# The second layer norm moved from the attention steps into the routed expert steps

### What is the reference?

```python
xn = layernorm(x)
out = attention(xn) + xn
norm2 = gamma * (out - mean(out)) / sqrt(var(out) + 1e-8) + beta
result = x + norm2 + experts(xn) + shared_expert(xn)
```

### What was edited?

The second layer norm leaves the attention phase: the tail of a step now ends when the heads are divided by their sums, and that quotient is stored in `part_dram`. In the routed steps a pair of steps takes up one batch. In the even step of a pair the quotient, `xn` and `x` are loaded. In the odd step GpSimd adds quotient and `xn`; VectorE takes the mean, and in one operation subtracts it and multiplies by gamma; ScalarE squares and sums; VectorE forms the variance, GpSimd its root, and VectorE the reciprocal deviation. In the next pair's even step ScalarE scales the rows and GpSimd adds `x + beta`. For the first 8 batches GpSimd also adds the result into `acc`, which until now holds the shared expert's output alone; for the others it is stored in `part_dram` and loaded again in the last 8 steps. The rows' buffers are those from which rows were scattered before and into which results are gathered later.

Out of the attention phase (its operations on GpSimd and ScalarE too, and the loads of `osum` and `res`):

```diff
-            def out_subtract(b):
-                for i in range(NT):
-                    last = vec.tensor_scalar(y[:, i], osum[:, i], sm2[:, 1, i:i + 1], None, ALU.subtract)
-                last.then_inc(a2_ready, 1)
...
-            def out_gamma(b):
-                for i in range(NT):
-                    last = vec.scalar_tensor_tensor(y[:, i], y[:, i], sm2[:, 8, i:i + 1], gamma_b[:], ALU.mult, ALU.mult)
-                last.then_inc(y_scaled, 1)
...
-                        if s == AT_OUT[0]:
-                            out_centre(i - 1)
-                        if s == AT_OUT[1]:
-                            out_subtract(i - 1)
-                        if s == AT_OUT[2]:
-                            out_variance(i - 1)
-                        if s == AT_OUT[3]:
-                            out_scale(i - 1)
-                        if s == AT_OUT[4]:
-                            out_gamma(i - 1)
...
-                    await_(sp, y_done, i)
+                    await_(sp, o_normed, GROUPS * i)
```

Into the routed steps (SyncE, GpSimd, ScalarE, VectorE in this order):

```diff
+            def load_norm(pair):
+                sp.wait_ge(norm_read, pair)
+                for dst, src in ((out_y, part_dram), (out_sum, xn_dram), (out_res, t["x"])):
+                    sp.dma_start(dst, src[pair - 1].rearrange("(t p) c -> p t c", p=P)).then_inc(norm_in, 16)
...
+            def norm_sum(pair):
+                pool.wait_ge(norm_in, 48 * pair)
+                gp.tensor_tensor(out_sum, out_sum, out_y, ALU.add).then_inc(sum_ready, 1)
...
+            def norm_root(pair):
+                pool.wait_ge(v2_ready, pair)
+                gp.tensor_tensor(sm2[:, 3], sm2[:, 2], half[:], ALU.pow).then_inc(s2_ready, 1)
+            def norm_end(pair, home):
+                pool.wait_ge(y_scaled, pair)
+                pool.wait_ge(res_ready, NT * pair)
...
+                gp.tensor_tensor(out_whole, out_y, out_res, ALU.add).then_inc(norm_read, 1)
+                if home == "acc":
+                    pool.wait_ge(norm_read, pair + 1)
+                    at = acc[:, pair - 1]
+                    gp.tensor_tensor(at, at, out_whole, ALU.add).then_inc(norm_acc, 1)
+            def routed_step(n, par, r, begins, ends, home):
+                if par == 1 and begins is not None:
+                    norm_sum(begins)
+                cut_low(r + 2, par, (0, 1))
+                if par == 0 and ends is not None:
+                    norm_end(ends, home)
+                if par == 1 and begins is not None:
+                    norm_beta(begins)
+                    norm_root(begins)
+                cut_low(r + 2, par, range(2, PIECES))
...
                 if k is not None:
                     cut_high(k, par, (0, 1))
+                if par == 0 and ends is not None:
+                    norm_scale(ends)
+                if par == 1 and begins is not None:
+                    norm_squares(begins)
                 tile(n, par, 1)
...
+            def norm_centre(pair):
+                dve.wait_ge(sum_ready, pair)
+                vec.tensor_reduce(outs[0], out_sum, AX_X, ALU.add).then_inc(out_chain, 1)
+                dve.wait_ge(out_chain, 6 * pair - 5)
+                vec.tensor_scalar(outs[1], outs[0], -1.0 / C, None, ALU.mult).then_inc(mean_ready, 1)
+                dve.wait_ge(mean_ready, pair)
+                for i in range(NT):
+                    last = vec.scalar_tensor_tensor(out_y[:, i], out_sum[:, i], sm2[:, 1, i:i + 1], gamma_b[:],
+                                                    ALU.add, ALU.mult)
+                last.then_inc(centred, 1)
...
                 tile(n, par, 0)
...
                     x_low(n + 1, 1 - par)
+                if begins is not None:
+                    norm_centre(begins)
                 last_result()
+                if begins is not None:
+                    norm_variance(begins)
                 tile(n, par, 1)
+                if begins is not None:
+                    norm_deviation(begins)
                 tile(n, par, 2)
                 tile(n, par, 3)
```

More of the change, by code:

```diff
@@ L91, in attention_phase @@
         zeros = sb("zeros", [P, rows_dram.shape[2] * C // P])
-        gamma_b, beta_b, bv_b = sb("gamma_b", [P, C]), sb("beta_b", [P, C]), sb("bv_b", [P, C])
+        bv_b = sb("bv_b", [P, C])
         rbias_b = sb("rbias_b", [P, E])
@@ L109, in attention_phase @@
         mkT = sb("mkT", [2 * NT, P], BF16)
-        res, osum = sb("res", [P, NT, C]), sb("osum", [P, NT, C])
         xhl = sb("xhl", [P, 2, NC, S], R32)
@@ L127, in attention_phase @@
         y = sb("y", [P, NT, C])
-        junk, vs = sb("junk", [P, NT, C], BF16), sb("vs", [P, NT])
-        sm2 = sb("sm2", [P, 9, NT])
         s_ps = [ps(f"s_ps{i}", [P, S]) for i in range(2)]
@@ L138, in attention_phase @@
          qk_ps, qf_ready, r1_done, b1_done, b2_done, v_ps, v_out, vaug_done, mk_ps, mk_out,
-         mk_stored, s_scored, s_max, st_scored, exp_done, pv_done, ot_copied, o_ps, o_normed, res_in,
-         res_ready, osum_ready, a2_ready, vs_done, v2_ready, s2_ready, y_scaled, y_done, y_stored, chain_ln,
-         chain_neg, chain_out, chain_norm, chain_quot, q_ready, normed) = [sem(n) for n in (
+         mk_stored, s_scored, s_max, st_scored, exp_done, pv_done, ot_copied, o_ps, o_normed,
+         y_stored, chain_ln, chain_neg, chain_norm, chain_quot, q_ready, normed) = [sem(n) for n in (
              "w_in rows_in consts consts_dve w_cut rw_ps rw_cut setup_sem bcol_ps bcol_ok pads x_in a_ready "
@@ L144, in attention_phase @@
              "qf_ready r1_done b1_done b2_done v_ps v_out vaug_done mk_ps mk_out mk_stored s_scored s_max "
-             "st_scored exp_done pv_done ot_copied o_ps o_normed res_in res_ready osum_ready a2_ready vs_done "
-             "v2_ready s2_ready y_scaled y_done y_stored chain_ln chain_neg chain_out chain_norm chain_quot "
+             "st_scored exp_done pv_done ot_copied o_ps o_normed y_stored chain_ln chain_neg chain_norm chain_quot "
              "q_ready normed").split()]
@@ L184, in attention_phase @@
         AT_RELU = 4
-        AT_OUT_SQUARE = 12
         AT_SQUARE = 9
         AT_NORMALISE = (23, 29, 40, 5)
-        AT_OUT = (9, 10, 13, 15, 16)
         AT_X_LOW = (5, 8)
@@ L234, in _ @@
             load_x(0)
-            for dst, src in ((gamma_b, t["gamma"]), (beta_b, t["beta"]), (bv_b, t["bv"]), (rbias_b, t["rb"])):
+            for dst, src in ((bv_b, t["bv"]), (rbias_b, t["rb"])):
                 sp.dma_start(dst[:], src.rearrange("(a n) -> a n", a=1).to_broadcast([P, src.shape[0]])
@@ L376, in quotient @@
                 gp.tensor_tensor(xn[:], ln_q[:], product, ALU.add).then_inc(normed, 1)
-            await_(pool, rows_in, 16 * 7)
+            await_(pool, rows_in, 16 * 5)
             def body(i, par, tail, attend, maxima, project, norm):
[L381 to L386, removed]
                 if project:
@@ L390, in body @@
                     third(i + 2, 0)
-                if tail:
-                    await_(pool, v2_ready, i)
-                    gp.tensor_tensor(sm2[:, 3], sm2[:, 2], half[:], ALU.pow).then_inc(s2_ready, 1)
                 if project:
@@ L400, in body @@
                     second(i + 2, 2)
[L401 to L404, removed]
                 if project:
@@ L469, in body @@
                         tile_out(i + 2, AT_K.index(s))
[L470 to L474, removed]
                     if s == AT_COPY[0] and attend:
@@ L516, in _ @@
             setup(vec.tensor_tensor(wv[1][:, :, 0:C], wst[:, 2], wv[0][:, :, 0:C].bitcast(F32), ALU.subtract))
-            await_(dve, rows_in, 16 * 7)
+            await_(dve, rows_in, 16 * 5)
             for a in range(2):
@@ L532, in _ @@
             neg_begin, _, neg, neg_end = chain(dve, chain_neg, 2)
-            out_begin, _, out, out_end = chain(dve, chain_out, 7)
             def fold(src16, final, do):
@@ L772, in _ @@
             await_(pe, consts_dve, 1)
-            await_(pe, rows_in, 16 * 7)
+            await_(pe, rows_in, 16 * 5)
             for c in range(NC):
@@ L1007, in ffn_phase @@
         ident = sb("ident", [P, P])
+        gamma_b, beta_b, half = sb("gamma_b", [P, C]), sb("beta_b", [P, C]), sb("exponent", [P, NT])
+        junk, vs = sb("junk", [P, NT, C], BF16), sb("vs", [P, NT])
+        sm2 = sb("sm2", [P, 9, NT])
         gate = sb("gate", [P, 5, TILES])
@@ L1029, in ffn_phase @@
         xt = ps("xt", [P, NC, S])
+        out_y, out_sum, out_res, out_whole = (rows[:, k] for k in range(4))
         places_of = [[rows[:, 0], rows[:, 1]], [rows[:, 2], rows[:, 3]],
@@ L1040, in ffn_phase @@
          y_ready, y_out, y_stored, stored, diff_ready, exp_ready, route_chain, consts, consts_dve,
-         both_ready, ranks_ready, slots_ready, final_chain, final_done) = [sem(n) for n in (
+         both_ready, ranks_ready, slots_ready, final_chain, final_done, params_in, norm_in, sum_ready, res_ready,
+         mean_ready, centred, vs_done, v2_ready, s2_ready, out_chain, y_scaled, norm_read, norm_acc,
+         norm_stored) = [sem(n) for n in (
```

(133 more changed lines are left out.)

### What did one profiled run look like?

How to read it: one execution, slowest core, us unless ns; L and a number is a source line. 1 busy time by engine, 2 the same in 40 slices (tenths; PEclk the granted TensorE clock), 3 DMA queues, 4 the chain that set the end, 5 groups by cost and what they waited for, 6 DMA issues and landing times. The chain is left out here.

```text
span 2309.0 us, 39980 instructions
## 1 busy us (share of the span) xinstructions
PE 1920.9 (83%) x13171; PEld 1385.2 (60%) x13172; DVE 1436.0 (62%) x3064; ACT 1010.9 (44%) x1935; POOL 1098.2 (48%) x880
## 2 busy tenths in 40 slices
PE   0478888797887888889946975999999999998886
PEld 0234544354454444555415864888888888887776
DVE  6588888787887878887736432444444444443675
ACT  0125555454554555555642332455545554453221
POOL 5334554444553534553126774444444444443775
PEclk9679998898998999999977996999999999999898
DMA  1765667476566666657325643454444444442665
GB/s 40 163 126 102 138 141 140 115 136 130 109 137 130 132 114 112 143 126 144 58 73 203 219 153 119 137 160 149 145 136 157 152 143 139 154 155 94 189 201 155
DMA packets 219949, 315.75 MB, mean 137 GB/s; under 512 B 18890, under 2 KB 180308, under 8 KB 213588
## 3 DMA queue, kind: packets, MB, share of 16 engines
q1 hardware_dynamic: 207508, 280.21, 48.6%
q0 software_dynamic: 12288, 33.57, 4.5%
HBM read 204.62 MB, written 109.08 MB: 136 GB/s over the span
## 5 line engine op out<-in xcount | busy, mean ns | idle before, releaser
L424 ACT ACTIVATE pT<-st_ps 128x512 f32<-128x512 f32 (+1 forms) x704 | 385.6, 557 | 484.8 <-PE st_ps L845 441.0
L1505 PE MATMUL gu<-xc,w_up_h 128*128 128x512 f32 x1760 | 555.2, 397 | 43.2 <-DVE hf L1397 21.7
L646 DVE TENSOR_REDUCE mx<-s_ps 128x1 f32<-128x512 f32 (+3 forms) x704 | 435.9, 637 | 133.9 <-PE s_ps L824 84.6
L822 PE MATMUL s_ps<-k_aug,q_aug 97*128 97x512 bf16 (+3 forms) x1024 | 302.1, 328 | 161.1 <-DVE mx L646 143.0
L1505 PEld LDWEIGHTS gu<-xc,w_up_h 128*128 128x128 f32 x1760 | 327.0, 190 | 124.8 <-issue 60.6
L1232 POOL TENSOR_TENSOR w_up_l<-w_raw,w_up_h 128x512 fp32r<-128x512 f32 x164 | 210.0, 1303 | 402.6 <-ACT w_up_h L1278 402.6
L1505 PE MATMUL gu<-xc,w_up_l 128*128 128x512 f32 x880 | 346.0, 393 | 0.0
L822 PEld LDWEIGHTS s_ps<-k_aug,q_aug 97*128 97x128 bf16 x1024 | 104.6, 103 | 349.0 <-DVE mx L646 268.4
L843 PE MATMUL st_ps<-q_aug,k_aug 99*128 99x512 bf16 (+3 forms) x1024 | 292.5, 318 | 11.2 <-ACT pT L424 10.7
L1283 ACT ACTIVATE sil<-gu 128x512 f32<-128x512 f32 x220 | 129.7, 590 | 379.9 <-PE gu L1505 379.6
L1397 DVE TENSOR_TENSOR hf<-sil,gu 128x512 f32<-128x512 f32 x220 | 151.0, 686 | 210.8 <-ACT sil L1283 210.7
(11 more groups left out here) (194 smaller groups left out, 3273.3 us busy)
## 6 DMA issues: line engine op xcount, KB each, us to landing
w_raw<-in_L_ffn_w_dram SPq DMA_DIRECT2D x117, 512.0 KB, 5.3
part_scr<-parts SPq DMA_DIRECT2D x64, 384.0 KB, 4.9
q_aug<-part_scr SPq DMA_DIRECT2D x192, 128.0 KB
k_aug<-part_scr SPq DMA_DIRECT2D x192, 128.0 KB
expert_rows<-zeros SPq DMA_DIRECT2D x32, 640.0 KB, 5.6
xr<-expert_rows SPq DMA_DIRECT2D x39, 512.0 KB, 3.8
expert_results<-yo SPq DMA_DIRECT2D x39, 512.0 KB, 3.3
x_sb<-in_L_attn_x_dram SPq DMA_DIRECT2D x16, 512.0 KB, 6.5
```

What stands on the lines that cost most here:

```text
L424: fn(pT[:, j % 2, h:h + heads, 0:w], unit_view(st_ps[u % 2], heads, w), ACT.Exp).then_inc(exp_done, 1)
L646: vec.tensor_reduce(mx[:, q, h:h + heads], unit_view(s_ps[u % 2], heads, keys), AX_X, ALU.max).then_inc(s_max, 2)
L822: mm(v[:, n], q_aug[par][0:ROWS_S, h0 + n, P * q:P * (q + 1)], k_aug[par][0:ROWS_S, h0 + n, 0:keys], start=True, stop=False)
L1505: last = mm(gu[m % 2][:, a], w_up[wpar][x][:, a, c, P * m:P * (m + 1)], xc[par][:, y, c], start=k == 0, stop=k == 3 * NC - 1)
```

### How fast was the old version?

| | before |
|---|---|
| median of 3 runs | 2308.09 us |
| the profiled execution's own time | 2310.74 us |
| span in the profile | 2309.0 us |
| TensorE (PE) busy | 1920.9 us, 83% |
| VectorE (DVE) busy | 1436.0 us, 62% |
| ScalarE (ACT) busy | 1010.9 us, 44% |
| GpSimd (POOL) busy | 1098.2 us, 48% |

### What happened to the run time?

New time over old: 1.0111, so slower.

| | before | after |
|---|---|---|
| median | 2309.57 us (8 runs) | 2334.78 us (7 runs) |
| lowest to highest | 2306.48 to 2315.52 us | 2329.68 to 2342.59 us |
| span in the profile | 2309.0 us | 2328.6 us |

The kernel is slower by 1.1%: ratio 1.0111, 95% interval 1.0093 to 1.0129. The forecast was 2240 us.

A forecast was written before the change was run, and what follows sets the result against it. Attention steps were taken as TensorE held up in places by VectorE, routed steps as bound by TensorE. 2308 - 85 (72 attention steps, 13 last norm) + 16 (routed steps) = 2239, stated as 2240 us, range 2200 to 2285.

The forecast's parts named there:

- I charge 1 us a norm, 16 us: Routed steps: taking in the norm costs 1 us for each norm, 16 us added in all.
- what is tight: Routed steps: order is tight; rows load only after the norm before ends, low weight cuts come behind the norm's pieces.
- some 5.5 us that fit: Routed steps: a norm adds some 5.5 us on VectorE over two steps; nearly all the norm's work fits.
- The prediction's other side: Routed steps: waits on VectorE and GpSimd delay hidden tiles and weight cuts, 6 us a norm, 2319 us; slower 0.08.
- About 4.5 us a step, 72 us in 16 steps: Attention steps: without VectorE's norm work, TensorE's idle time and part of the half clock return, 72 us saved.
- most of 4 us a step: Attention steps: most of TensorE's 4 us idle time a step around VectorE's norm work comes back.
- The last norm at the end of the attention phase: End of the attention stage: the last batch's norm stood alone, a serial chain of about 13 us that leaves.
- the transfers, GpSimd's and ScalarE's share: Routed steps: a norm adds 4.5 us on ScalarE and some 12 on GpSimd over two steps; nearly all fits.

### Why was the prediction wrong?

**The main cause.** The time was lost in the routed steps: 756.6 us after the change against 676.1 before, for the same matmuls. In every odd step the pieces of the norm stood ahead of hidden tiles 1 and 2 in VectorE's program, and TensorE waited for those tiles, twice for each of the 16 norms, 53.5 us in all. In one such step it stood 1.42 and 1.80 us, and after the second wait ran part of an up product at a granted clock of 0.64 of full speed; such slower matmuls make up 21.9 us of the loss. With VectorE's part of the norm left out, and the other engines' parts and the transfers kept, the routed steps took 679.0 us and the kernel 2257.02 us.

**What made tiles 1 and 2 late.** Three things did, each shown by a run. The rows came late, behind three loads of weights: with the rows loaded first the kernel took 2299.94 us. GpSimd's operations held VectorE's up: with the beta adds moved away from the product with gamma, and nothing else changed, it took 2299.30 us. And five dependent small operations stood between tiles 1 and 2: with one in their place it took 2302.18 us. The first and the third together gave 2271.36 us; rows first and the five operations behind tile 3, with the whole norm computed, gave 2267.75 us.

**"I charge 1 us a norm, 16 us": the step that failed.** It cost 5.0 us a norm, 80.5 us. The prediction named the late rows and the weight cuts as what is tight, but took VectorE's work as some 5.5 us that fit; the operations took 9.0 us (1.22 + 1.24 + 3.56 + 0.15 + 0.17 + 1.07 + 1.20 + 0.17 + 0.18). With GpSimd idle beside them the same ones are about 4.1 us, an estimate that puts 0.17 for the mean, 1.67 for the products and 0.16 for each of the two held ones of the chain, as the runs show them elsewhere. The prediction had itself read, in the attention steps, a cast of 0.43 us that takes 2.17 us while GpSimd adds, and did not ask what GpSimd does beside the norm in the routed ones. And the fit was judged by a share: VectorE was busy for less than half of the routed steps. But its free time there lies in a few places. VectorE's timeline of a routed step before the change:

```profile
1712.10 1.22 DVE L1421 COPY yo<-yp 128x1024 f32<-128x1024 f32 x1 [2.83 <-PE yp L1521]
1715.38 0.69 DVE L1397 TENSOR_TENSOR hf<-sil,gu 128x512 f32<-128x512 f32 x1 [2.05 <-ACT sil L1283]
...
1718.29 0.69 DVE L1397 TENSOR_TENSOR hf<-sil,gu 128x512 f32<-128x512 f32 x1 [0.83 <-ACT sil L1283]
```

It has 2.83 us before it copies a result, 2.05 us after it, and under 1 us at every other place. The mean and the product with gamma, 6.0 us together ahead of tile 1, cost TensorE no wait for that tile where the rows were there in time. The chain, 2.9 us ahead of tile 2 in a place with 0.83, cost one in every kernel that kept it there.

**The prediction's other side had the mechanism.** It said that the norm's waits could delay hidden tiles and weight cuts, 6 us a norm and 2319 us. The tiles were the cause, with 5.0 us a norm. The weight cuts were a small part: TensorE's wait for them was about 0.9 us a norm, and it shows only in the kernels in which tile 2 is in time.

**"About 4.5 us a step, 72 us in 16 steps": too much.** The attention steps gave 42.6 us, 2.7 a step. TensorE's idle time fell by only 12.7 us in all of them (166.7 to 154.0), and the same 7080 matmuls took 29.9 us less at a higher clock (877.63 to 847.70 us busy; granted clock 0.90 to 0.93). The term that was mis-sized is the idle time: most of 4 us a step was expected back, and 0.8 came. TensorE's waits for the row maxima, before and after the change (us in all, times, longest):

```profile
PE s_ps L822 <- DVE mx L646: 143.0, 137, 10.0
PE s_ps L747 <- DVE mx L614: 129.0, 130, 9.6
```

Laid over VectorE's own rows, 23.8 us of the 143.0 fall on the product with gamma and 16.2 on the cast; after the change 1.6 us of these 40.0 are left. So the norm did hold TensorE where the prediction saw it. But the waits as a whole fell by 14.0 us only: beside other operations of VectorE some 12 us came up, and in places where VectorE itself stood some 13. Why, no run tried.

**What held.** The last norm at the end of the attention phase was put at 13 us, and that stretch became 15.8 us shorter. That the transfers, GpSimd's and ScalarE's share fit into the routed steps was right: together they cost 2.9 us.

### What carries over to other kernels?

Work that is moved to an engine with free time has to fit the gaps between the pieces that another engine waits for, in program order; a busy share of 45% says nothing about a gap of 3 us. So look up in the timeline where the longest gap is, have the inputs there before it begins, and put what is left where nothing waits for it: the same norm cost 80.5 us in the routed steps in one order and 17.3 us in another. And where GpSimd runs beside VectorE, price VectorE's operations from rows in which both run.

### What did the runs show of the hardware that was not expected?

A VectorE operation on 4 columns took as long as GpSimd's running operation had to go. In the kernel after the change the mean of 4 columns took 1237 ns in all 16 norms (0.17 us in the attention phase before it), while a weight cut ran. With the rows loaded first and the chain behind tile 3 it began at other points of a cut, and took 169 to 1278 ns; in 13 of the 16 norms it ended 24 to 30 ns after the cut. In the chain, a product and a sum of 4 columns took 1.07 and 1.20 us, ending at 1714.10 and 1715.33 us; GpSimd's pair of cuts ran from 1712.79 to 1715.31 us. A reciprocal that began beside the same cuts, at 1712.83 us, took 0.17 us, as it does elsewhere. The products with gamma, each beside beta adds of the same size, took 947 ns and 480 ns without them.

The Trainium skill's page "SBUF — State Buffer" (Terms) says of the pair of ports that VectorE and GpSimd share that it is "Lock-allocated, exclusive, held for the full instruction". These durations agree with it: the held operations end with GpSimd's. By the same page of the Trainium skill (section "SBUF: two separate sides") a VectorE operation in a mode that uses both ports takes the lock, and so does one with two inputs in SBUF when GpSimd's operation reads SBUF; the chain's two operations have two such inputs and the reciprocal has one. That the mean over 4 columns is held because of its mode is not shown by any run here.

TensorE's clock fell without a long pause: in one step it stood 1.42 us and, after about 3 us of work, 1.80 us; the granted clock of 1716 to 1719 us was 0.64, and that of 1717 to 1720 us 0.50, the lower of its two levels. Over all routed steps the same 3953 matmuls took 698.0 us busy with both waits, 685.7 to 689.0 us where one of them was taken away, and 677.7 to 678.5 us where both were.
